# A fused cross-attention kernel on one core: all periods written out, dense weights tilted and split later

## The chip, the cores and the metric

The kernel runs on one core of one Trainium2 chip. The metric is the device time of the launch in microseconds (us); the time before is the median of three runs.

## The reference

For each of 32 batches, `x` is 256 x 256 and `ctx` is 120 x 256, all in float32. Two layers follow each other:

```python
# layer 0: cross attention with 16 heads of 16, then a feed-forward block
qn = layer_norm(x, ln_q_g, ln_q_b)
q, k, v = heads(qn @ Wq + bq), heads(ctx @ Wk + bk), heads(ctx @ Wv + bv)
attn = softmax(q @ k.T / sqrt(16))
x1 = x + (attn @ v) @ Wo + bo
x2 = x1 + silu(layer_norm(x1, ln_ff_g, ln_ff_b) @ W1 + b1) @ W2 + b2      # W1 256 x 1024, W2 1024 x 256
# layer 1: linear attention over the same ctx, then a layer norm
Q, K = elu(x2), elu(ctx)
x3 = x2 + (Q @ (K.T @ ctx)) / (Q @ sum(K) + 1e-6)
out = layer_norm(x3, gamma, beta)
```

## The kernel before, in words

Every float32 operand of a large matmul is split into a high and a low part (`_hi`, `_lo`), and a product is three matmuls (high by low, low by high, high by high; `split_mm`, L321, and the lines L436, L529 of the feed-forward block). ACT makes the high parts, VectorE (DVE) or GpSimd (POOL) the low ones.

The five engines each run their own program, ordered by hand; semaphores tie them together. The unit of order is a *period*. In period n the engines work on six batches at once: `g` = n+1 is loaded and its row statistics are taken, `f` = n gets its projections to queries, keys and values (context transposed at L376, `project_kv`, `k_columns` L472, `x_columns`, `project_q`), `a` = n-1 its scores (L452), row maxima (DVE, L921), exponentials (ACT, L804) and products with the values (L559), `b` = n-2 its output projection, its second layer norm and the state of the linear attention, `d` = n-3 its feed-forward block (L436 up, L529 down), `e` = n-4 its linear attention and last layer norm. So period 0 has only a batch `f`, period 1 also an `a`, period 2 also a `b`, and the first use of W1 and W2 is in period 3.

`periods` (from L187) writes out the periods -1 to 5, runs a hardware loop of 12 turns with two periods each (6 to 29), and writes out 30 to 35. In the loop the counts that a wait compares with stand in registers.

SP issues all DMAs in program order. In a period it loads `g`'s context, copies the row maxima of `a` into `q_stack` (L281), loads `g`'s x, copies `f`'s queries into `q_stack` (three DMAs, L291) and then `f`'s keys into `k_stack` (six DMAs, L304); the scores of the next period wait for both copies. A wait of SP holds back every later DMA.

**The set-up of the weights** stands in period 0. The layer norms' gains and shifts are folded into the weights ("tilted"): for Wq by `query_tilt` (PE, L332, L333), `set_up_query` (DVE, L855, L860) and `wq_hi` (ACT, L769); for W1 by `ffn_tilt` (PE, L343, L344: a float32 product of W1 and b1 into the banks S 0 and 1), then `dense_lo` on DVE (L875: W1 scaled, plus that product), then `dense_hi` on ACT (L665 Wo, L668 W1, L671 W2) and the low parts on DVE (L879, L883, L885). `spread_rows` (PE, L351 to L354) spreads bias rows over the partitions, `dense_rows` (DVE, L890 to L893) copies them out in period 1, and the scores of the first `a` wait for that (`dense_set`). On PE, `ffn_tilt` and `spread_rows` follow `project_q` of period 0; on ACT and DVE the dense set-up stands at the end of period 0. The raw W1 lies in `act_f`, the raw W2 in `probs_all`, b1 in `probs`.

POOL begins with memsets: the identity, `k_stack` (L1142, L1146), then `v_aug`, `c_hi`, `c_lo` (L1148 to L1153, semaphore `fixed_set`). ACT waits for `fixed_set` ahead of its first `cT_hi` (L718), the first step of the key and value projection. Then POOL takes the first layer norm's factors (L1159 to L1167, semaphore `shift1`), which ACT's `xn` (L694) needs.

Of the kernel before, what the change touches and what calls it, by code (L numbers as in the profile page):

```python
# [31 lines left out]
def build(nc, x, ctx, Wq, bq, Wk, bk, Wv, bv, Wo, bo, W1, b1, W2, b2,  # L32
# [5 lines left out]
    H = 16  # L38
# [15 lines left out]
    with es:  # L54
# [63 lines left out]
        x2, q_phi = sb("x2", [P, QT, D]), sb("q_phi", [P, QT, D])  # L118
# [9 lines left out]
        b1_row = probs[0:1].rearrange("o h q -> o (h q)")[:, 4 * D:4 * D + FF]  # L128
        bq_row = aug[0:1, 0]
        w1_in = act_f[:].rearrange("p u (i n) -> p (u i n)", i=2).rearrange("p (k n) -> p k n", k=KD)  # L130
        w2_in = probs_all[:, H // 2:H].rearrange("p h q -> p (h q)").rearrange("p (c n) -> p c n", n=D)
# [9 lines left out]
        gain_loaded, wo_w1_loaded = sem("gain_loaded"), sem("wo_w1_loaded")  # L141
# [40 lines left out]
        SMALL_COUNT, DENSE_SMALL_COUNT, FIXED_COUNT = 16 * 3, 16 * 8, 3  # L182
# [3 lines left out]
        def periods(eng, period, set_up_projections=None):  # L186

            def line(n):  # L190
                return [Batch(m // 2, m % 2) if 0 <= m < B else None for m in (n + 1, n, n - 1, n - 2, n - 3, n - 4)]

            for n in range(-1, 6):
                period(eng, *line(n))
                if n == -1 and set_up_projections is not None:
                    set_up_projections()
            with eng.Fori(0, B // 2 - 4) as j:
                period(eng, Batch(j + 3, 1), Batch(j + 3, 0), Batch(j + 2, 1), Batch(j + 2, 0), Batch(j + 1, 1), Batch(j + 1, 0))
                period(eng, Batch(j + 4, 0), Batch(j + 3, 1), Batch(j + 3, 0), Batch(j + 2, 1), Batch(j + 2, 0), Batch(j + 1, 1))
            for n in range(B - 2, B + 4):  # L200
                period(eng, *line(n))
# [14 lines left out]

        def is_last(b):
            return b is not None and isinstance(b.half, int) and number(b) == B - 1

        @block.sync  # L220
        def _(sp):
# [36 lines left out]
            sp.dma_start(b1_row, b1.rearrange("(a d) -> a d", a=1)).then_inc(dense_small_loaded, 16)  # L258
# [14 lines left out]
            def period(sp, g, f, a, b, d, e):  # L273
                new = g is not None and not (isinstance(g.half, int) and g.half == 0)
                if new:
                    load_c(g)
                if a is not None:

                    for ready, part, src in ((maxT_hid, 0, maxT_hi), (maxT_split, 1, maxT_lo)):
                        sp.wait_ge(ready, done(a))  # L280
                        sp.dma_start(q_stack[96 + 2 * part:98 + 2 * part, a.slot].bitcast(F32),  # L281
                                     src[:].bitcast(F32)).then_inc(max_stacked, 16)
                if new:
                    load_x(g)
                if f is not None:
# [7 lines left out]
                if f is not None:  # L293
# [7 lines left out]
                    for part, src in enumerate((k_hi, k_lo, k_hi)):  # L301
                        for ab in range(2):
                            r = 32 * part + DH * ab
                            sp.dma_start(k_stack[r:r + DH, ab].bitcast(F32), src[64 * ab:64 * ab + 64].bitcast(F32)  # L304
                                         ).then_inc(k_stacked, 16)
                if e is not None:
# [9 lines left out]
        def _(pe):  # L316
# [18 lines left out]
            def ffn_tilt():  # L335

                pe.wait_ge(wo_w1_loaded, 16 * 2)
                pe.wait_ge(dense_small_loaded, DENSE_SMALL_COUNT)
                pe.wait_ge(dense_spread, 1)
                for i in range(2):  # L340
                    n = slice(i * BANK, (i + 1) * BANK)
                    for k in range(KD):
                        nc.tensor.matmul(S[:, i], ff_tilt_wide[:, k], w1_in[:, k, n], start=(k == 0), stop=False)  # L343
                    last = nc.tensor.matmul(S[:, i], ff_tilt_row[:], b1_row[:, n], start=False, stop=True)  # L344
                last.then_inc(b1_ps, 1)

            def spread_rows():

                pe.wait_ge(dense_spread, 1)
# [115 lines left out]
            def k_columns(f, a, e):  # L465
# [5 lines left out]
                for g in range(KD):  # L471
                    last = nc.tensor.transpose(X[:, 1, g * LK:(g + 1) * LK], k_rows[:, g * P:(g + 1) * P], ident[0:LK, 0:LK])  # L472
# [16 lines left out]
            def x_columns(f):  # L489
                pe.wait_ge(xn_set, done(f))  # L490
                pe.wait_ge(k_split, done(f))
# [72 lines left out]
            def period(pe, g, f, a, b, d, e):  # L564
# [42 lines left out]
                if f is not None:  # L607
                    k_columns(f, a, e)
# [13 lines left out]
                if f is not None:  # L622
                    x_columns(f)
                up(3)
# [3 lines left out]
                if f is not None:  # L628
# [3 lines left out]
                    if is_first(f):  # L632
                        ffn_tilt()
# [24 lines left out]
        def _(act):  # L658
# [3 lines left out]
            def dense_hi():  # L662
                act.wait_ge(wo_w1_loaded, 16 * 2)
                act.wait_ge(dense_small_loaded, DENSE_SMALL_COUNT)
                nc.scalar.copy(wo_hi[:], wqkvo_in[:, 3]).then_inc(dense_hid, 1)  # L665
                act.wait_ge(w1_set, 1)
                for k in range(KD):
                    nc.scalar.copy(w1_hi[:, k], w1_in[:, k]).then_inc(dense_hid, 1)  # L668
                act.wait_ge(w2_loaded, 16)

                nc.scalar.activation(w2_hi[:], w2_in, ACT.Identity, scale=0.5).then_inc(dense_hid, 1)  # L671

            def period(act, g, f, a, b, d, e):
# [48 lines left out]
                if e is not None:  # L722
                    act.wait_ge(qpT_ps, done(e))
                    wait(act, la_ps, QT * number(e))
                    columns_hi(qpT_hi, 1).then_inc(qpT_hid, 1)
                if f is not None:
                    act.wait_ge(kv_rows_ps, done(f))
# [8 lines left out]
                    act.wait_ge(shift1, done(f))  # L736
                    wait(act, xT_ps, number(f))
                    normalise(0, xn, xs[:, f.slot]).then_inc(xn_set, 1)
# [13 lines left out]
                if f is not None:  # L752
# [4 lines left out]
                    for g_ in range(KD):  # L757
                        nc.scalar.activation(k_hi[:, g_], X[:, 1, g_ * LK:(g_ + 1) * LK], ACT.Identity,
                                             bias=cols[:, 1, g_:g_ + 1]).then_inc(k_hid, 1)
                if not is_last(d):  # L760
# [3 lines left out]
                if f is not None:  # L764
                    act.wait_ge(xT_ps, done(f))
                    wait(act, q_ps, number(f))
                    if is_first(f):
                        act.wait_ge(wq_set, 1)
                        nc.scalar.copy(wq_hi[:], wq_raw[:]).then_inc(wq_hid, 1)  # L769
# [17 lines left out]
                if f is not None:  # L787
# [3 lines left out]
                    if is_first(f):  # L791
                        dense_hi()
# [26 lines left out]
        def _(dve):  # L819
# [52 lines left out]
            def dense_lo():  # L872
                dve.wait_ge(b1_ps, 1)
                for k in range(KD):
                    last = V.scalar_tensor_tensor(out=w1_in[:, k], in0=w1_in[:, k], scalar=cols[:, 5, k:k + 1],  # L875
                                                  in1=S[:, 0:2].rearrange("p b n -> p (b n)"), op0=ALU.mult, op1=ALU.add)
                last.then_inc(w1_set, 1)
                dve.wait_ge(dense_hid, 1)
                V.tensor_tensor(wo_lo[:], wqkvo_in[:, 3], wo_hi[:].bitcast(F32), ALU.subtract)  # L879
                dve.wait_ge(w1_set, 1)  # L880
                for k in range(KD):
                    dve.wait_ge(dense_hid, 2 + k)
                    V.tensor_tensor(w1_lo[:, k], w1_in[:, k], w1_hi[:, k].bitcast(F32), ALU.subtract)  # L883
                dve.wait_ge(dense_hid, 4)
                V.scalar_tensor_tensor(out=w2_lo[:], in0=w2_in, scalar=0.5, in1=w2_hi[:].bitcast(F32), op0=ALU.mult,  # L885
                                       op1=ALU.subtract)
# [130 lines left out]
            def period(dve, g, f, a, b, d, e):  # L1017
                if is_last(e):
# [5 lines left out]
                    return  # L1024
                if e is not None:
# [35 lines left out]
                if f is not None:  # L1061
# [3 lines left out]
                    for c in range(KD):  # L1065
                        last = V.scalar_tensor_tensor(out=k_lo[:, c], in0=X[:, 1, c * LK:(c + 1) * LK],
# [3 lines left out]
                    if is_first(f):  # L1070
                        set_up_query()
# [14 lines left out]
                if f is not None:  # L1086
                    dve.wait_ge(xT_hid, done(f))
                    lo_part(xT_lo[:], bank(1), xT_hi[:]).then_inc(xT_split, 1)
                    if is_first(f):
                        spread_dense()  # L1090
# [173 lines left out]
```

## Time and profile before

| | |
|---|---|
| median of three runs | 947.58 us (945.89 to 948.71) |
| the profiled execution's own time | 947.57 us |
| its span in the trace | 945.8 us |
| PE busy | 902.0 us (95%) |
| DVE, ACT, POOL busy | 675.7, 578.9, 557.9 us |

Between the span and the time of the same execution lie 1.8 us. A busy PE is a row of overlapping matmuls, so its busy share tells that something was in it and not that it ran at its best; what tells more is where it waited, and at which clock it ran. Times in the rows are us from the start of the span.

### The profile page before, as it was taken

To read this page: it belongs to the slowest core of one execution; us is meant where nothing else is said; L and a number is where in the kernel's file an instruction comes from. 1 tells how busy PE (TensorE), PEld (TensorE's weight loads), DVE (VectorE), ACT (ScalarE), POOL (GpSimd) and SP (SyncE) were. 2 spreads that over 40 slices of the span, in tenths; PEclk is the share of its full clock that TensorE was granted. 3 is DMA by queue.
4 is the path that set the end of the run, shared out by engine and by line. 5 is a ranking of instruction groups with operands and counts; after the bars stand their busy time and mean duration, and the time that the engine had idled before them with its cause. 6 is when DMAs were issued, how large, how long until landed. Compare 5 with 4: busy or idle time off the path is not lost.

```text
span 945.8 us, 23681 instructions
## 1 busy us (share of the span) xinstructions
PE 902.0 (95%) x7646; PEld 821.8 (87%) x7646; DVE 675.7 (71%) x1546; ACT 578.9 (61%) x1259; POOL 557.9 (59%) x911
## 2 busy tenths in 40 slices
PE   4778999999999999999999999999999999999996
PEld 2457999999999999999999999999999999998885
DVE  4455777777777777777777777777777777777756
ACT  2345666666766666667666666676666666766542
POOL 5102456665676666666765656667566566666556
PEclk9678999999999999999999999999999999999998
DMA  5344432344444324444443334444333444443100
GB/s 166 49 73 62 68 55 60 63 67 78 78 73 67 60 58 64 68 78 78 67 69 58 60 58 76 78 78 61 69 60 56 66 77 78 78 64 51 26 12 34
DMA packets 56176, 62.36 MB, mean 66 GB/s; under 512 B 8006, under 2 KB 43595, under 8 KB 56140
## 3 DMA queue, kind: packets, MB, share of 16 engines
q1 hardware_dynamic: 56140, 61.91, 38.2%
q8 instruction: 19, 0.31, 0.2%
q14 instruction: 17, 0.14, 0.1%
HBM read 15.48 MB, written 8.39 MB: 25 GB/s over the span
## 4 chain that ended last, share of the span: by engine, by line
PE 82%; DVE 9%; issue 4%; ACT 2%; POOL 1%; DMA 1%; SPq 0%; DVEq 0%; POOLq 0%; ACTq 0%
PE X L529 17%; PE X L321 16%; PE X L436 15%; PE S L545 7%; PE X L559 6%; PE S L321 5%; PE S L452 5%; PE X L360 4%; DVE neg_max L921 3%; PE S L398 3%; PE S L360 2%; PE X L376 1%; DVE stats L897 1%; DVE act_f L929 1%; DVE x L1077 1%
## 5 line engine op out<-in xcount | busy, mean ns | idle before, releaser
L1204 POOL TENSOR_TENSOR a_lo<-act_f,a_hi 128x512 fp32r<-128x512 f32 x128 | 164.1, 1294 | 177.7 <-ACT a_hi L684 177.7
L804 ACT ACTIVATE probs_all<-S 120x512 f32<-120x512 f32 x256 | 135.4, 605 | 30.6 <-PE S L545 30.6
L436 PE MATMUL X<-hT_lo,w_hi 128*128 128x256 f32 x512 | 148.1, 289 | 0.0
L529 PE MATMUL X<-w_lo,a_hi 128*128 128x256 f32 x512 | 145.2, 284 | 0.0
L690 ACT ACTIVATE th<-X 128x512 f32<-128x512 f32 x128 | 75.9, 593 | 112.1 <-PE X L436 112.1
L436 PE MATMUL X<-hT_hi,w_lo 128*128 128x256 f32 x512 | 142.8, 279 | 0.0
L436 PE MATMUL X<-hT_hi,w_hi 128*128 128x256 f32 x512 | 142.7, 279 | 0.0
L529 PE MATMUL X<-w_hi,a_lo 128*128 128x256 f32 x512 | 142.4, 278 | 0.0
L529 PE MATMUL X<-w_hi,a_hi 128*128 128x256 f32 x512 | 142.4, 278 | 0.0
L921 DVE TENSOR_REDUCE neg_max<-S 128x8 f32<-128x960 f32 x128 | 141.3, 1146 | 0.6 <-PE S L452 0.6
L929 DVE SCALAR_TENSOR_TENSOR act_f<-th,X 128x512 f32<-128x512 f32 x128 | 87.0, 679 | 34.1 <-ACT th L690 34.0
L1159 POOL TENSOR_SCALAR var_eps<-mv 128x2 f32<-128x2 f32 x95 | 18.4, 194 | 152.3 <-DVE mv L904 149.7
L436 PEld LDWEIGHTS X<-hT_hi,w_lo 128*128 128x128 f32 x512 | 96.5, 189 | 0.0
L529 PEld LDWEIGHTS X<-w_lo,a_hi 128*128 128x128 f32 x512 | 96.5, 188 | 0.0
L436 PEld LDWEIGHTS X<-hT_lo,w_hi 128*128 128x128 f32 x512 | 96.2, 188 | 0.2 <-DVE act_f L929 0.2
L529 PEld LDWEIGHTS X<-w_hi,a_lo 128*128 128x128 f32 x512 | 96.3, 188 | 0.0
L529 PEld LDWEIGHTS X<-w_hi,a_hi 128*128 128x128 f32 x512 | 96.2, 188 | 0.0
L436 PEld LDWEIGHTS X<-hT_hi,w_hi 128*128 128x128 f32 x512 | 96.0, 188 | 0.0
L684 ACT CAST a_hi<-act_f 128x512 fp32r<-128x512 f32 x128 | 79.1, 618 | 0.2 <-DVE act_f L929 0.2
L545 PE MATMUL S<-q_stack,k_stack 100*120 100x256 f32 x512 | 78.0, 284 | 0.7 <-DVE hT_lo L908 0.4
L452 PE MATMUL S<-k_stack,q_stack 96*128 96x240 f32 x512 | 72.6, 286 | 3.6 <-DMA k_stack<-k_hi 2.2
L1162 POOL TENSOR_TENSOR rstd<-var_eps,minus_half 128x2 f32<-128x2 f32 x95 | 69.9, 736 | 8.9 <-POOL var_eps L1159 2.0
(174 smaller groups left out, 2426.4 us busy)
## 6 DMA issues: line engine op xcount, KB each, us to landing
q_stack<-q_hi SPq DMA_DIRECT2D x64, 256.0 KB, 5.2
xs<-in_x_dram SPq DMA_DIRECT2D x32, 256.0 KB, 2.7
q_stack<-q_lo SPq DMA_DIRECT2D x32, 256.0 KB, 7.0
out_dram<-x_tiles SPq DMA_DIRECT2D x31, 256.0 KB, 2.1
k_stack<-k_hi SPq DMA_DIRECT2D x128, 60.0 KB, 4.3
cs<-in_ctx_dram SPq DMA_DIRECT2D x32, 120.0 KB, 2.1
k_stack<-k_lo SPq DMA_DIRECT2D x64, 60.0 KB, 4.1
act_f<-in_L_xattn_W_dram SPq DMA_DIRECT2D x1, 1024.0 KB, 8.3
```

The lines of the kernel that those rows point to most:

```text
L321: last = nc.tensor.matmul(out_, stat(c, s), mov(c, m), start=(i == 0), stop=(i == len(parts) - 1))
L436: last = nc.tensor.matmul(o, (w1_hi, w1_lo)[s][:, c, m * P:(m + 1) * P], (hT_hi, hT_lo)[v][:, c], start=(n == 0), stop=(n == len(parts) - 1))
L452: last = nc.tensor.matmul(S[:, p // 2, (p % 2) * LQ:(p % 2) * LQ + 2 * LK], q_stack[0:96, a.slot, p, t * P:(t + 1) * P], k_stack[0:96, :, ...
L529: last = nc.tensor.matmul(X[:, 0, t * D:(t + 1) * D], (a_hi, a_lo)[s][:, u, lo:lo + P], (w2_hi, w2_lo)[v][:, 2 * u + i], start=(u == 0 and ...
L545: last = nc.tensor.matmul(S[0:LK, p % 4, ab * LQ:(ab + 1) * LQ], k_stack[0:100, ab, p], q_stack[0:100, a.slot, p], start=True, stop=True)
L684: nc.scalar.copy(a_hi[:, u], act_f[:, u]).then_inc(a_hid, 1)
L690: nc.scalar.activation(th[:, u % 2], X[:, 2 + u % 2], ACT.Tanh, scale=0.5).then_inc(th_set, 1)
L804: nc.scalar.activation(probs[:, 2 * p:2 * p + 2], S[0:LK, p % 4].rearrange("k (h q) -> k h q", h=2), ACT.Exp).then_inc(probs_set, 1)
L921: V.tensor_reduce(neg_max[:, t].rearrange("p (a m) -> p m a", a=2)[:, pairs], S[:].rearrange("p b n -> p (b n)").rearrange("p (m n) -> p m ...
L929: V.scalar_tensor_tensor(out=act_f[:, u], in0=th[:, u % 2], scalar=1.0, in1=X[:, 2 + u % 2], op0=ALU.add, op1=ALU.mult).then_inc(act_set, 1)
L1162: G.tensor_tensor(rstd[:, i], var_eps[:, i], minus_half[:], ALU.pow).then_inc(rstd_sem, 1)
L1204: G.tensor_tensor(a_lo[:, u], act_f[:, u], a_hi[:, u].bitcast(F32), ALU.subtract).then_inc(a_split, 1)
```

## The change

All periods are written out, without the loop. The set-up of the dense weights is taken apart: Wo's stays in period 0, W2's split goes to period 1 (ACT after the keys' high part, DVE at the end of the period), W1's tilt and split go to period 2: `ffn_tilt` on PE between `x_columns` and `max_columns`, into the banks X 2 and 3 in place of S 0 and 1; the tilt on DVE after the maxima's low part; the split on ACT and DVE after the queries' parts. `linear_state` of the first `b` now waits for the tilt to be read (`w1_set`). W2 is loaded into a buffer shared with `th`, `x2` and `q_phi`, and b1 is loaded in period 1. In period 0, `x_columns` goes ahead of `k_columns` (which takes another bank), the query set-up and `xn` go ahead of the keys' steps on DVE and ACT, and SP copies keys before queries. POOL sets `v_aug`, `c_hi` and `c_lo` before `k_stack`.

```diff
-        th = sb("th", [P, 2, BANK])
+        late = sb("late", [P, 2 * BANK + 2 * QT * D])
+        th = late[:, 0:2 * BANK].rearrange("p (u n) -> p u n", u=2)
...
+        b1_row = x3_tiles[0:1, 1:3].rearrange("o i t e -> o (i t e)")
+        w2_in = late[:].rearrange("p (c n) -> p c n", n=D)
...
-            for n in range(-1, 6):
+            for n in range(-1, B + 4):
                 period(eng, *line(n))
...
-            with eng.Fori(0, B // 2 - 4) as j:
-                period(eng, Batch(j + 3, 1), Batch(j + 3, 0), Batch(j + 2, 1), Batch(j + 2, 0), Batch(j + 1, 1), Batch(j + 1, 0))
-                period(eng, Batch(j + 4, 0), Batch(j + 3, 1), Batch(j + 3, 0), Batch(j + 2, 1), Batch(j + 2, 0), Batch(j + 1, 1))
-            for n in range(B - 2, B + 4):
-                period(eng, *line(n))
...
@@ SP, period @@
+                if a is not None and is_first(a):
+                    sp.wait_ge(proj_set, 1)
+                    sp.dma_start(b1_row, b1.rearrange("(a d) -> a d", a=1)).then_inc(b1_loaded, 16)
...
+                    for copy in (copy_keys, copy_queries) if is_first(f) else (copy_queries, copy_keys):
+                        copy()
...
@@ PE @@
+            def ffn_tilt(f):
+                pe.wait_ge(v_copied, done(f))
+                pe.wait_ge(b1_loaded, 16)
                 pe.wait_ge(dense_spread, 1)
...
+                        nc.tensor.matmul(X[:, 2 + i], ff_tilt_wide[:, k], w1_in[:, k, n], start=(k == 0), stop=False)
...
             def linear_state(b, d, f):
...
+                if is_first(b):
+                    pe.wait_ge(w1_set, 1)
...
                 if f is not None:
+                    if is_first(f):
+                        x_columns(f)
                     k_columns(f, a, e)
...
-                if f is not None:
+                if f is not None and not is_first(f):
                     x_columns(f)
+                if b is not None and is_first(b):
+                    ffn_tilt(f)
                 up(3)
...
                     project_q(f)
                     if is_first(f):
-                        ffn_tilt()
                         spread_rows()
...
@@ ACT, period @@
                 if f is not None:
+                    if is_first(f):
+                        normalise_x()
+                        act.wait_ge(wq_set, 1)
+                        nc.scalar.copy(wq_hi[:], wq_raw[:]).then_inc(wq_hid, 1)
                     act.wait_ge(kv_rows_ps, done(f))
...
+                if a is not None and is_first(a):
+                    w2_high()
                 if not is_last(d):
                     gate(1)
...
                     columns_hi(q_hi, 1).then_inc(q_hid, 1)
                     if is_first(f):
-                        dense_hi()
+                        wo_high()
+                if b is not None and is_first(b):
+                    w1_high()
...
@@ DVE, period @@
+                    if is_first(f):
+                        set_up_query()
+                        x_low()
...
                     last.then_inc(k_split, 1)
                     if is_first(f):
-                        set_up_query()
+                        spread_dense()
...
                     lo_part(maxT_lo[:], S[0:H, 0, 0:LQ], maxT_hi[:]).then_inc(maxT_split, 1)
+                if b is not None and is_first(b):
+                    w1_tilted()
...
                     if is_first(f):
-                        dense_lo()
+                        wo_low()
+                if b is not None and is_first(b):
+                    w1_low()
...
                     mean_variance(0, stat1, mv1, g)
+                if a is not None and is_first(a):
+                    w2_low()
...
@@ POOL @@
+            G.memset(v_aug[:], 0.0).then_inc(fixed_set, 1)
+            pool.wait_ge(fixed_set, 1)
...
+            pool.wait_ge(fixed_set, FIXED_COUNT)
             G.memset(k_stack[:].bitcast(F32), 0.0).then_inc(k_fixed, 1)
...
             pool.wait_ge(k_fixed, 9)
-            G.memset(v_aug[:], 0.0).then_inc(fixed_set, 1)
...
```

## Rows read from the trace of the kernel before

**Rows 1.** PE's own waits, 115 to 840 us: who was waited for, total, times, longest.
```profile
PE X L321 <- DVE xT_lo L908: 0.2, 1, 0.2
```
**Rows 2.** PE's order of time, first transposes of periods 4, 5, 6, 30, 31: start, length.
```profile
113.59 0.42 PE L376 MATMUL X<-ident,cs 120*128 120x120 f32 x2
...
140.94 0.42 PE L376 MATMUL X<-ident,cs 120*128 120x120 f32 x2
...
167.91 0.42 PE L376 MATMUL X<-ident,cs 120*128 120x120 f32 x2
...
819.30 0.42 PE L376 MATMUL X<-ident,cs 120*128 120x120 f32 x2
...
846.33 0.42 PE L376 MATMUL X<-ident,cs 120*128 120x120 f32 x2
```
**Rows 3.** DMA queues, 300 to 840 us: packets of PE's instruction queue, MB, share.
```profile
q8 instruction: 1, 0.02, 0.0%
```
**Rows 4.** The chain that ended last, 16 to 50 us: start, length, piece.
```profile
16.46 0.98 ACT xn L694 x2
...
21.10 0.61 DVE xT_lo L908
...
21.84 2.90 PE X L321 x12
24.75 2.89 PE S L343 x4
...
28.68 1.91 PE S L343 x4
30.60 1.07 PE S L344 x2
31.69 2.48 DVE act_f L875 x2
...
36.09 1.91 ACT w_hi L671
...
41.73 2.93 PE X L321 x6
...
47.58 2.13 DVE neg_max L921 x2
```
**Rows 5.** POOL's order of time, first layer norm of batch 0.
```profile
13.40 0.19 POOL L1167 TENSOR_SCALAR shift<-mean_rstd 128x2 f32<-128x2 f32 x1 [0.19 <-POOL mean_rstd L1164]
```
**Rows 6.** DVE's order of time; in brackets the idle time before and its releaser.
```profile
12.27 0.41 DVE L908 TENSOR_TENSOR cT_lo<-X,cT_hi 128x240 fp32r<-128x240 f32 x1 [0.76 <-ACT cT_hi L718]
...
62.98 0.41 DVE L908 TENSOR_TENSOR cT_lo<-X,cT_hi 128x240 fp32r<-128x240 f32 x1 [3.99 <-ACT cT_hi L718]
```
**Rows 7.** PE's order of time in periods 0 and 1.
```profile
18.71 0.63 PE L360 MATMUL X<-ident,xn 128*128 128x128 f32 x4 [1.88 <-DVE k_lo L1066]
...
31.58 1.13 PE L351 MATMUL S<-x_tiles,bv_wide 128*128 128x256 f32 x4
...
35.25 0.66 PE L376 MATMUL X<-ident,cs 120*128 120x120 f32 x2
```
**Rows 8.** Busy time by stretch: length, PE, PEld, DVE, ACT, POOL (counts), granted clock, DMA.
```profile
20.20:26.90 6.70, 5.06 (x15) 3.74 (x16) 2.84 (x8) 1.69 (x4) 0.00 (x0) 0.50 0.00 0
27.00:33.70 6.70, 6.70 (x19) 2.87 (x18) 2.01 (x2) 0.00 (x0) 0.00 (x0) 1.00 1.01 133
```
**Rows 9.** DMA issues, 0 to 60 us: count, KB each, median us to landing.
```profile
q_stack<-q_lo SPq DMA_DIRECT2D x2, 256.0 KB, 7.1
```
**Rows 10.** SP's order of time in period 0: the keys' first issues.
```profile
28.22 1.23 SPq L304 DMA_DIRECT2D k_stack<-k_hi  x2
```
**Rows 11.** ACT's order of time in periods 1 and 2.
```profile
51.87 0.59 ACT L660 CAST xT_hi<-X 128x512 fp32r<-128x512 f32 x1 [4.24 <-PE X L360]
...
82.93 4.03 ACT L804 ACTIVATE probs_all<-S 120x512 f32<-120x512 f32 x8 [0.39 <-PE S L545]
```
**Rows 12.** PE's order of time in period 2, where the change puts the tilt.
```profile
76.98 0.39 PE L485 MATMUL S<-ident,neg_max 128*16 128x128 f32 x2 [1.80 <-DVE neg_max L921]
```

More of the change, by code:

```diff
@@ L218, in is_last, with k_bank @@
             return b is not None and isinstance(b.half, int) and number(b) == B - 1
+        def k_bank(f):
+            return 2 if is_first(f) else 1
         @block.sync
@@ L273, in period, with copy_queries @@
             def period(sp, g, f, a, b, d, e):
[L274 to L284, printed above, removed]
-                if f is not None:
+                def copy_queries():
                     if b is not None:
@@ L292, in period, with copy_keys @@
                                      ).then_inc(q_stacked, 16)
-                if f is not None:
+                def copy_keys():
                     if is_first(f):
@@ L305, in period @@
                                          ).then_inc(k_stacked, 16)
+                new = g is not None and not (isinstance(g.half, int) and g.half == 0)
+                if new:
+                    load_c(g)
+                if a is not None and is_first(a):
+                    sp.wait_ge(proj_set, 1)
+                    sp.dma_start(b1_row, b1.rearrange("(a d) -> a d", a=1)).then_inc(b1_loaded, 16)
+                if a is not None:
+                    for ready, part, src in ((maxT_hid, 0, maxT_hi), (maxT_split, 1, maxT_lo)):
+                        sp.wait_ge(ready, done(a))
+                        sp.dma_start(q_stack[96 + 2 * part:98 + 2 * part, a.slot].bitcast(F32),
+                                     src[:].bitcast(F32)).then_inc(max_stacked, 16)
+                if new:
+                    load_x(g)
+                if f is not None:
+                    for copy in (copy_keys, copy_queries) if is_first(f) else (copy_queries, copy_keys):
+                        copy()
                 if e is not None:
@@ L471, in k_columns @@
                 for g in range(KD):
-                    last = nc.tensor.transpose(X[:, 1, g * LK:(g + 1) * LK], k_rows[:, g * P:(g + 1) * P], ident[0:LK, 0:LK])
+                    last = nc.tensor.transpose(X[:, k_bank(f), g * LK:(g + 1) * LK], k_rows[:, g * P:(g + 1) * P], ident[0:LK, 0:LK])
                 last.then_inc(k_ps, 1)
@@ L490, in x_columns @@
                 pe.wait_ge(xn_set, done(f))
-                pe.wait_ge(k_split, done(f))
+                if not is_first(f):
+                    pe.wait_ge(k_split, done(f))
                 rows_to_columns(X[:, 1], xn).then_inc(xT_ps, 1)
@@ L725, in period, with normalise_x @@
                     columns_hi(qpT_hi, 1).then_inc(qpT_hid, 1)
+                def normalise_x():
+                    act.wait_ge(shift1, done(f))
+                    wait(act, xT_ps, number(f))
+                    normalise(0, xn, xs[:, f.slot]).then_inc(xn_set, 1)
                 if f is not None:
+                    if is_first(f):
+                        normalise_x()
+                        act.wait_ge(wq_set, 1)
+                        nc.scalar.copy(wq_hi[:], wq_raw[:]).then_inc(wq_hid, 1)
                     act.wait_ge(kv_rows_ps, done(f))
@@ L735, in period @@
                     last.then_inc(v_copied, 1)
-                    act.wait_ge(shift1, done(f))
-                    wait(act, xT_ps, number(f))
-                    normalise(0, xn, xs[:, f.slot]).then_inc(xn_set, 1)
+                    if not is_first(f):
+                        normalise_x()
                 if a is not None:
@@ L1024, in period, with x_low @@
                     return
+                def x_low():
+                    dve.wait_ge(xT_hid, done(f))
+                    lo_part(xT_lo[:], bank(1), xT_hi[:]).then_inc(xT_split, 1)
                 if e is not None:
@@ L1065, in period @@
                     for c in range(KD):
-                        last = V.scalar_tensor_tensor(out=k_lo[:, c], in0=X[:, 1, c * LK:(c + 1) * LK],
+                        last = V.scalar_tensor_tensor(out=k_lo[:, c], in0=X[:, k_bank(f), c * LK:(c + 1) * LK],
                                                       scalar=cols[:, 1, c:c + 1], in1=k_hi[:, c].bitcast(F32), op0=ALU.add,
@@ L1085, in period @@
                     maxima(a, 1, 1)
[L1086 to L1090, printed above, removed]
+                if f is not None and not is_first(f):
+                    x_low()
                 if d is not None and not is_last(d):
```

61 lines of the change are left out of this document (28 added, 33 removed).

## The prediction

> **What bounds the kernel now.** I read PE's own waits first, because PE is the engine that is never free. Over 725 us in the middle it waited once, for 0.2 us [rows 1]. There only the length of PE's own instruction stream counts, and work moved between other engines there changes nothing. So the change can act in two places: in the loop, if the loop itself costs PE something, and in the first periods, where PE waits.
>
> For the first I take the starts of the periods [rows 2]. The loop's 24 periods run from 167.91 to 819.30, that is 651.39 us or 27.14 each. Period 30, written out and with the same work, takes 846.33 - 819.30 = 27.02. The written-out periods 4 and 5 take 27.35 and 26.97, 27.16 on average; the first of them still follows the start-up.
>
> For the second I take the chain that ended last, over the first 50 us [rows 4]. There the reader is to see that the end of `project_q` (21.84 + 2.90 = 24.74) is followed by PE's tilt of W1 (to 31.67), the tilt on DVE (to 34.17), the splits of W1 and W2 (36.09 + 1.91 = 38.00 on ACT, a DVE step behind it), and only then by the second batch's key and value projection at 41.73. None of it is needed before period 3.
>
> Durations come from one execution of 947.57 us, whose span is 945.8: 1.8 us lie around it. It stands at the median of the runs (947.58), so a sum made against it needs no shift.
>
> **Part A, the start.** I follow period 0 in the new order.
> - Key and value projection: DVE's `cT_lo` starts at 12.27 after 0.76 us of idling for ACT's `cT_hi` [rows 6], which waited for POOL's late memsets. With those first, `cT_lo` starts at 11.5; the matmuls start some 0.15 after its 0.41 and take 2.93 [rows 4, 6], so 12.1 to 15.0. POOL does the same memsets in sum, so `shift1` still comes at 13.40 + 0.19 = 13.6 [rows 5]; the wait added on POOL has only the `k_stack` memsets behind it, which SP needs some 5 us later.
> - `xn`, now ahead of the keys' copies on ACT, runs 13.6 to 14.7 (0.98 [rows 4]). PE's transposes of x follow the projection: 0.63 in the row [rows 7], up to twice that at the low clock, so to about 15.9; the transposes of k, which wait for ACT's `wq_hi` and `k_rows`, are no longer: to 16.5. Then ACT's `k_hi` and `xT_hi` (0.6 each [rows 11]) to 17.8 and DVE's `xT_lo` (0.61 [rows 4]) to 18.4. The query set-up on DVE and ACT lies beside this. `project_q` starts at 18.5 in place of 21.84, and ends at 21.4 at the low clock (2.90) or about 20.2 at the high one.
> - Then only `spread_rows`. It took 35.25 - 31.58 = 3.7 us [rows 7], mostly at the full granted clock (1.00, 2.4 GHz, from 27 to 33.7; 0.50, 1.2 GHz, from 20.2 to 26.9 [rows 8]). All at full clock I put 3.1, all at half clock 6.2. So it ends between 23.3 and 27.6; I take 26.0, about 5 us at a clock that rises on the way as in the row of before.
> - The next projection started 6.5 us after PE's transposes of the second context (35.25 to 41.73) because ACT and DVE were in the splits. Without them it is transposes 0.66, one ACT step 0.37, one DVE step 0.41 and hand-overs: 1.6 us. So it starts at 27.6 in place of 41.73: **-14.1 us**, bounds -12.5 (all at half clock) and further.
> - What is late next: the copies for the first scores. SP now issues six key copies, 0.61 each [rows 10], before the queries: from 19.0, when the keys are split, to 22.7, and the queries' third copy at 24.0. That lands 7.1 us later [rows 9], at 31.1. The first scores, four matmuls, take about 1.0 (an estimate between the four transposes' 0.63 [rows 7] and twice that), so the maxima can start no earlier than 32.2 in place of 47.58 [rows 4]: the gain is capped at -15.4. By the projection the maxima start at 33.5, so the copies are just hidden, by about 1.3 us.
>
> W2's split in period 1 I cost at nothing: ACT idles 4.24 us ahead of `xT_hi` [rows 11] and gets 1.91 us there [rows 4]; DVE idles 3.99 us ahead of period 2's `cT_lo` [rows 6] and gets about 2.4, as long as the tilt's 2.48 on as many words [rows 4]. Uncovered, they would cost 1.9 and 2.4. SP's load of b1 waits for a semaphore set 20 us before and is one issue; it delays `q_stack`'s maxima by nothing, as those wait for ACT anyway.
>
> **Part B, the tilt in period 2.** Positions are those of the trace of before; the shift of A comes off both sides. PE idled 1.80 us ahead of the transposes of the maxima at 76.98 [rows 12], so `ffn_tilt` starts at 75.2. At full clock it takes 2 x (1.91 + 1.07) = 5.96 [rows 4], at half clock twice that, 11.9 (its first pair, 2.89 in the rows, stood mostly in the half-clock stretch). So the maxima's transposes, and `project_q` and `hidden_columns` queued behind them on PE, come at 81.2 instead of 76.98: +4.2; at half clock +10.2. DVE's tilt (2.48) then lies beside `project_q` and the transposes of the hidden rows, with at most a few tenths over. `linear_state`'s new wait for it holds back the transposed scores on PE, but those wait for `hT_lo`, behind the same tilt on DVE. ACT's split (1.91) stands directly ahead of `kv_hi` and the exponentials, which waited only 0.39 [rows 11]: +1.5. DVE's low part ends about a us after it and covers itself under the first exponentials; if not, +1. In return `project_q` may run at full clock behind an unbroken PE, -0.8. Sum 4.2 + 1.5 = 5.7, I take **+5.5**, bounds +4.9 and +11.7. Period 3 is short of slack, so nothing of it is regained.
>
> **Part C, no loop.** Period 30's 27.02 against 27.14: 24 x 0.115 = **-2.8 us**. Bounds from the other written-out periods: 26.97 gives -4.1, the mean of periods 4 and 5, 27.16, gives +0.5, and 27.35 gives +5.0. I take the row that has neither loop nor start-up before it.
>
> The loop's 540 us saw one packet on PE's instruction queue [rows 3], so its code stayed on the chip and a turn's end cost 54.28 - 54.04 = 0.24 us. The Trainium skill, "Runtime: NRT & Kernel Launch", section "Instruction fetch mechanics", says that prefetch is purely sequential and that a taken branch whose target lies outside a window of two pages stalls for a fetch. That would make the unrolling worth far more than 0.24 us a turn; the row of the queue shows no such fetch here. Were one hidden in the turn's end all the same, it could be no longer than 54.28 - 2 x 26.97 = 0.34 us, and the sum of all parts would be -12.7 instead of -11.4.
>
> **Sum.** -14.1 + 5.5 - 2.8 = -11.4. Span 945.8 - 11.4 = 934.4, time 947.6 - 11.4 = **936.2 us**.
>
> **The rivals.**
> 1. *The tilt runs cold.* `spread_rows` and `ffn_tilt` both run at half clock, because the stretch that raised it is gone or comes in pieces. For it: from 20 to 27 us PE was three quarters busy at 0.50 [rows 8]. Against: an unbroken PE got 1.00 right after. -12.5 + 11.7 - 2.8 = -3.6: 944.0.
> 2. *The loop cost nothing.* Written-out periods take 27.16 as periods 4 and 5 did: -14.1 + 5.5 + 0.5 = -8.1: 939.5. This is also the case where that half of the change doesn't do what it says.
> 3. *Everything overlaps better.* The start goes to the cap of the copies, the tilt to its lower bound, periods to 26.97: -15.4 + 4.9 - 4.1 = -14.6: 933.0.
> 4. *The longer program is fetched too slowly, and the kernel gets slower.* In the written-out part each engine must be fed new code for all of 24 more periods; the place is PE's order of time, as gaps within a period that no semaphore ends. It decides from (14.1 - 5.5) / 24 = 0.36 us a period above the loop's, 27.50. The worst row, 27.35, would give 943.8; at 27.7, 24 x 0.56 = 13.4, it is 947.6 - 8.6 + 13.4 = 952.4. Against it: period 30 ran on fetched code in 27.02.
>
> **How the numbers follow.** Forecast 0.64, rival 1 0.10, rival 2 0.13, rival 3 0.09, rival 4 0.04. Range: 933.0 to 943.0, from rival 3 to near rival 1; some 0.05 is left out on the fast side and 0.1 above. About 0.3% (2.8 us) is what a measurement can tell from no change: faster means under 944.7. That holds in the forecast, rivals 2 and 3 and half of rival 1: 0.91; same 0.05 from the rest of rival 1; slower 0.04.
>
> **What would show it.** Right: the second projection starts near 27.6, PE's transposes of period 2 near 48; the tilt stands in period 2 with about 6 us between the transposes of x and of the maxima; exponentials of period 2 some 5.5 us late against their own period; periods 6 to 29 all at 27.0. Wrong: first scores that wait for `q_stack`, PE at 0.50 in the tilt, ACT or DVE late in period 2 because of W2, periods over 27.2. If the full amount of A appears again later as PE's waits in period 3, the step "nothing is regained or lost" is the one that failed.

## The result, and the profile after

The changed kernel takes **932.06 us** (median of four runs, 930.40 to 933.36) against 946.74 for the kernel before on the same chip: ratio 0.984, 95% interval 0.982 to 0.987, 14.7 us faster. The forecast was 936.2 with a range of 933.0 to 943.0: the direction was right, the gain 3.3 us larger than forecast, and the time lies 0.9 us below the range. The profiled execution is the fastest of the four (930.40, span 928.6).

From the page of the kernel after (engines: busy time, share, instructions):

```profile
PE 893.5 (96%) x7646; PEld 817.6 (88%) x7646; DVE 673.9 (73%) x1546; ACT 578.1 (62%) x1259; POOL 557.6 (60%) x911
```

The work is the same (as many matmuls, 7646). Where the time went is read from the first transposes of each period in PE's order of time, as in [rows 2]. Kernel before, periods 1, 2 and 3:

```profile
35.25 0.66 PE L376 MATMUL X<-ident,cs 120*128 120x120 f32 x2
...
61.97 0.42 PE L376 MATMUL X<-ident,cs 120*128 120x120 f32 x2
...
87.58 0.43 PE L376 MATMUL X<-ident,cs 120*128 120x120 f32 x2
```

Kernel after, periods 1, 2, 3, 6, 30 and 31:

```profile
24.05 0.43 PE L385 MATMUL X<-ident,cs 120*128 120x120 f32 x2
...
46.86 0.43 PE L385 MATMUL X<-ident,cs 120*128 120x120 f32 x2
...
73.59 0.42 PE L385 MATMUL X<-ident,cs 120*128 120x120 f32 x2
...
153.78 0.43 PE L385 MATMUL X<-ident,cs 120*128 120x120 f32 x2
...
801.38 0.42 PE L385 MATMUL X<-ident,cs 120*128 120x120 f32 x2
...
828.37 0.42 PE L385 MATMUL X<-ident,cs 120*128 120x120 f32 x2
```

The differences between the two lists of starts add up to the whole:

| stretch | before | after | difference | forecast |
|---|---|---|---|---|
| up to period 2 | 61.97 | 46.86 | -15.11 | -14.1 (A) |
| period 2 | 25.61 | 26.73 | +1.12 | +5.5 (B) |
| periods 3, 4, 5 | 80.33 | 80.19 | -0.14 | 0 |
| periods 6 to 29 | 651.39 | 647.60 | -3.79 | -2.8 (C) |
| period 30 | 27.02 | 26.99 | -0.03 | 0 |
| 31 to the end | 99.47 | 100.23 | +0.76 | 0 |
| sum | 945.8 | 928.6 | -17.2 | -11.4 |

By these two executions the miss is 5.8 us, by the medians 3.3. Three quarters of the first (4.4) stand in one row: period 2, which holds the tilt. Period 2 also differs from one trace to the next, in the kernel before (25.61, and 24.60 in run 2) as in the changed one (26.73 to 28.5, run 10).

### The profile page after: what moved, and what is told of

It reads as the page before. It is cut to its first block, busy times and chain, and to the rows that moved or that the text cites. A ratio compares the mean times of both kernels' runs of the same rounds, so it can differ in the third digit from the quotient of the medians.

```text
span 928.6 us, 21799 instructions
## 1 busy us (share of the span) xinstructions
PE 893.5 (96%) x7646; PEld 817.6 (88%) x7646; DVE 673.9 (73%) x1546; ACT 578.1 (62%) x1259; POOL 557.6 (60%) x911
## 4 chain that ended last, share of the span: by engine, by line
PE 89%; DVE 4%; ACT 2%; issue 2%; POOL 1%; DMA 1%; SPq 1%; POOLq 0%; DVEq 0%; ACTq 0%
PE X L541 19%; PE X L445 18%; PE X L328 17%; PE S L557 7%; PE X L571 6%; PE S L461 6%; PE S L328 5%; PE X L369 5%; PE S L407 3%; PE S L369 2%; PE X L385 1%; DVE neg_max L953 1%; POOL k_stack L1195 1%; PE S L494 1%; DMA q_stack<-q_lo 1%
## 5 line engine op out<-in xcount | busy, mean ns | idle before, releaser
L707 ACT ACTIVATE late<-X 128x512 f32<-128x512 f32 x128 | 75.8, 592 | 112.7 <-PE X L445 112.7
L961 DVE SCALAR_TENSOR_TENSOR act_f<-late,X 128x512 f32<-128x512 f32 x128 | 87.1, 681 | 36.2 <-ACT late L707 36.0
L461 PE MATMUL S<-k_stack,q_stack 96*128 96x240 f32 x512 | 70.1, 279 | 3.6 <-DMA q_stack<-q_lo 1.6
```

The lines of the kernel that those rows point to most:

```text
L461: last = nc.tensor.matmul(S[:, p // 2, (p % 2) * LQ:(p % 2) * LQ + 2 * LK], q_stack[0:96, a.slot, p, t * P:(t + 1) * P], k_stack[0:96, :, ...
L707: nc.scalar.activation(th[:, u % 2], X[:, 2 + u % 2], ACT.Tanh, scale=0.5).then_inc(th_set, 1)
L961: V.scalar_tensor_tensor(out=act_f[:, u], in0=th[:, u % 2], scalar=1.0, in1=X[:, 2 + u % 2], op0=ALU.add, op1=ALU.mult).then_inc(act_set, 1)
```

## The experiments

All times are medians; each group of runs had its own runs of the kernel before (947.9, 947.8, 948.4 and 948.3 us), and the ratios are against those. The changed kernel has two medians, 932.06 and 933.15 (run 10), so a difference of about a us from it says nothing.

**1 and 2: the loop alone.** The changed kernel with the loop of [rows 2] put back:

```diff
-            for n in range(-1, B + 4):
+            for n in range(-1, 6):
...
+            with eng.Fori(0, B // 2 - 4) as j:
```

> The changed kernel with the loop of 12 turns put back; all the rest as changed. If the loop costs what the two traces show between the starts of periods 6 and 30 (651.39 us with it, 647.60 without), it is 3.8 us slower than the changed kernel: about 935.8. If that difference came from the new start (buffers, order) and not from the loop, it stays near 932 and its periods 6 to 29 take 26.98 on average. The forecast's step C said 2.8.

Measured 935.76 (ratio 0.987, 0.986 to 0.989): 3.7 slower than the changed kernel, 2.6 by its second median. And the kernel before with nothing but the loop written out:

> The kernel before with only the loop written out. If the loop's price stands by itself, periods 6 to 29 fall from 27.14 to 26.98 and the time from about 946.7 to 943. The rival that longer programs are fetched too slowly would show 27.2 or more a period and 948 or more. If the loop's removal and the new start only work together, it stays within 1 us of before.

Measured 944.06 (0.996, 0.995 to 0.997): 3.8 faster than before. Taken away alone or put back alone, the loop is worth about the same: 2.6 to 3.8 us by the medians, 3.6 (651.39 to 647.84) and 4.7 (652.28 for 647.60) by periods 6 to 29 of the traces. The longer program is fetched (38 packets on PE's instruction queue from 280 to 820 us of the kernel after, against one in [rows 3]), and the written-out periods still take 26.98 (26.99 in run 2).

**3: the tilt left out.**

```diff
                 if b is not None and is_first(b):
-                    ffn_tilt(f)
+                    pe.wait_ge(b1_loaded, 16)
...
-                    last = V.scalar_tensor_tensor(out=w1_in[:, k], in0=w1_in[:, k], scalar=cols[:, 5, k:k + 1],
-                                                  in1=X[:, 2:4].rearrange("p b n -> p (b n)"), op0=ALU.mult, op1=ALU.add)
-                last.then_inc(w1_set, 1)
+                dve.sem_inc(w1_set)
```

> The changed kernel with the tilt of W1 left out (PE's product and DVE's scaling; W1 is split as it was loaded, so the layer norm's gain and shift and b1 are missing from the result). It measures the price of the tilt in period 2. Theory 1 (the tilt keeps its price, and period 2 gained elsewhere from the full clock): PE's 5.8 us stood over a gap of about 3.3 us that DVE's maxima set, and DVE's 2.4 stood ahead of the last step before the exponentials, so 3 to 4.5 us go: 927.5 to 929. Theory 2 (the tilt cost only the 1.1 us by which period 2 grew, the rest was covered): about 931. The forecast had 5.5 us in all, of which 1.5 is ACT's split that stays: 928.

Measured 931.58 (0.983, 0.982 to 0.985): no difference to the changed kernel that can be measured, and period 2 took 27.08 us, *more* than with the tilt. First PE's order of time in period 2 without the tilt, then its stretches (length; PE, PEld, DVE, ACT, POOL busy; granted clock; DMA):

```profile
57.21 0.63 PE L369 MATMUL X<-ident,xn 128*128 128x128 f32 x4
61.09 0.59 PE L494 MATMUL S<-ident,neg_max 128*16 128x128 f32 x2 [3.26 <-DVE neg_max L949]
```
```profile
57.70:61.00 3.30, 0.14 (x2) 0.00 (x0) 3.15 (x7) 0.59 (x1) 1.61 (x5) 0.88 0.00 0
61.00:66.50 5.50, 5.41 (x24) 4.90 (x24) 1.42 (x3) 2.44 (x6) 2.41 (x4) 0.50 0.19 55
66.50:74.50 8.00, 6.42 (x49) 3.85 (x48) 5.20 (x12) 6.93 (x13) 1.95 (x6) 0.76 0.75 111
```

Where the tilt had been, PE waits 3.26 us for DVE's maxima, and then `project_q`, the hidden rows and the state run at a granted clock of 0.50 (1.2 GHz). Theory 1 had the gap right (3.3) and missed what the gap does to the clock; theory 2 had the time (931), but not for its reason, as run 4 shows. The start of the exponentials on ACT tells more than the whole period, with the tilt (kernel after) and without it:

```profile
68.94 4.02 ACT L830 ACTIVATE probs_all<-S 120x512 f32<-120x512 f32 x8
```
```profile
68.80 4.05 ACT L830 ACTIVATE probs_all<-S 120x512 f32<-120x512 f32 x8
```

From period 2's own start that is 22.08 us with the tilt and 21.31 without it: 0.77 sooner. What stands behind it took 4.65 us with the tilt and 5.77 without, where the clock was down a second time (0.76 in the last row above). That second dip is not shown to come from the gap: programs with the tilt have it too (run 10).

**4: the gap filled with something else.** Still no tilt, but 24 matmuls with no use in its place:

```diff
+                    for m in range(24):
+                        nc.tensor.matmul(X[:, 2, 0:D], wq_hi[:, 0, 0:P], wq_hi[:, 0], start=True, stop=True)
```

> The tilt left out as in the run before it (so the gain, shift and b1 of that layer norm are missing from the result), and 24 small matmuls with no use put in its place, about 2.8 us at the full clock, as long as the gap that the maxima leave. Clock theory: without the tilt PE waits 3.3 us, the granted clock falls to half and the rest of period 2 runs at 1.2 GHz; filled, it stays at 2.4 GHz and period 2 falls from 27.1 to 24 to 25 us, the time to 929 or less. Rival (the tilt is simply covered by other engines): filling changes nothing, 931 to 932, and period 2 stays at 27.

Measured 929.23 (0.981, 0.980 to 0.983); period 2 took 25.41. The filler and the stretch behind it:

```profile
58.15 3.12 PE L642 MATMUL X<-wq_hi 128*128 128x256 f32 x24
61.57 0.39 PE L494 MATMUL S<-ident,neg_max 128*16 128x128 f32 x2 [0.30 <-DVE neg_max L952]
```
```profile
58.10:61.50 3.40, 3.17 (x27) 2.96 (x25) 3.22 (x8) 0.59 (x1) 1.54 (x5) 1.00 0.02 5
61.50:66.00 4.50, 3.45 (x26) 2.99 (x27) 2.10 (x5) 3.06 (x6) 2.50 (x4) 1.00 0.24 58
66.00:73.40 7.40, 5.96 (x48) 3.22 (x47) 4.58 (x11) 6.32 (x13) 1.97 (x6) 0.82 0.88 122
```
```profile
67.68 4.05 ACT L833 ACTIVATE probs_all<-S 120x512 f32<-120x512 f32 x8
```

The maxima's transposes stand as late as in run 3 (13.5 us into period 2), but what follows runs at 1.00 up to 66.0, and the exponentials begin 19.64 us in. So the clock is what the tilt pays back: up to the exponentials it costs 2.4 us at an unbroken clock (22.08 against 19.64; 2.8 by the medians), and by keeping PE busy it saves the 1.7 us (21.31 against 19.64; 2.3 by the medians, whose intervals overlap a little) that its absence costs. Behind the exponentials the second dip stands here too, and takes the same 5.77 us as in run 3. Four of the five times (928.75 to 929.53) lie below all of run 3's (930.96 and more), which speaks against the rival that filling changes nothing; the 24 to 25 us and the 929 of the clock theory were missed narrowly.

**5: the tilt twice.** `for i in range(2)` in `ffn_tilt` becomes `for i in (0, 1, 0, 1)`.

> The changed kernel with PE's product for the tilt made twice in period 2. After the first one no gap is left (the maxima are done), so at the full clock the second costs its own length, 5.8 us: about 938. If the granted clock falls to half under it, up to 11 us: 943. If there is cover left, as theory 2 says, under 4: 936 or less.

Measured 938.42 (0.990, 0.989 to 0.992): 6.4 more, and period 2 took 32.67 us for 26.73. Without cover the product costs its full length, at the full clock (four halves of 1.88 + 1.12 to 1.98 + 1.12 in its rows). So the cover is one gap and no more, as expected.

**6: the same gap in the kernel before.** 18 useless matmuls in period 2, where PE waited 2.2 us for the keys' copy.

> The kernel before, with 18 small matmuls with no use in period 2, where PE waited 2.2 us for the copy of the keys. Clock theory: PE no longer falls to half clock there, the output projection and the second scores run at 2.4 GHz, and period 2 falls from 25.6 to 22.5 to 24 us, the time by 1.5 to 3 us, to about 945. Rival (the clock has no part): 18 matmuls last 2 to 3.8 us, so it is the same or up to 1.6 us slower.

Measured 947.65 against 947.79 (ratio 1.000, 0.999 to 1.001): nothing, so my expectation (1.5 to 3 us) was wrong. Its trace is of the fastest of its eleven executions (945.58). In it the clock stayed up and period 2 took 24.08 us for 25.61; its wait ahead of the maxima, to be held against the 1.80 of [rows 12]:

```profile
75.03 0.39 PE L485 MATMUL S<-ident,neg_max 128*16 128x128 f32 x2 [3.17 <-DVE neg_max L924]
```
```profile
61.20:71.80 10.60, 10.13 (x76) 8.60 (x72) 6.18 (x14) 4.35 (x12) 0.08 (x1) 1.00 0.57 75
```

PE reaches the maxima earlier and waits longer. That the filler kept the clock up is not shown: run 2's trace, the same program as the kernel before in these periods and without a filler, has the full clock there too, the same gap, and a period 2 of 24.60:

```profile
76.23 0.59 PE L480 MATMUL S<-ident,neg_max 128*16 128x128 f32 x2 [3.17 <-DVE neg_max L916]
```
```profile
62.71:73.00 10.29, 8.25 (x58) 6.52 (x54) 6.07 (x14) 4.25 (x12) 0.00 (x0) 1.00 0.51 67
```

Why the shorter period 2 of the trace is not found in the median stays open. But this is the number that the forecast lacked: at the full clock the gap ahead of the maxima is 3.2 us in the old order too, and only 1.8 at half clock.

**7: the keys late.** Three extra copies on SP ahead of period 1's keys.

> The changed kernel with three extra small copies issued ahead of period 1's keys on SP, 0.6 us each, so that the keys land 1.8 us later and PE's wait of 1.0 us in period 2 grows to about 2.8, a little more than in the kernel before. Clock theory: the granted clock falls to half after that wait, the output projection and part of the tilt run at 1.2 GHz, and period 2 grows by 4 to 8 us: 936 to 940. Rival (only the wait itself counts): 1.8 us or less, 934 at most.

Measured 933.23 (0.985, 0.983 to 0.987), about a us. PE's wait grew to 1.89 and not to 2.8, the clock stayed at 1.00 up to the tilt, and the miss of 4 to 8 us is mine: this wait did not bring the clock down. Run 8 has a longer one.

**8: the order of the first copies.** `copy_queries` ahead of `copy_keys` in period 0, as before.

> The changed kernel with SP's order in period 0 as before: queries, then keys. In the changed kernel the first scores waited 1.6 us for the last copy of the queries. If the copies set that point, queries first means keys from 23.7 to 27.4 and landed 4 to 6 us later, 31.5 to 33 in place of 30.7: 1 to 2 us slower, 933 to 934. If the projection sets it, as the forecast's step A had it, no difference: 932.

Measured 934.07 (0.986, 0.984 to 0.988). PE's longest wait in period 1, first in the kernel after, then here (total, times, longest):

```profile
PE S L461 <- DMA q_stack<-q_lo: 1.6, 1, 1.6
```
```profile
PE S L461 <- DMA k_stack<-k_hi: 3.8, 1, 3.8
```

The copies set the first scores in both; the new order saves some 2 us of waiting. The forecast had them "just hidden". Of the 2.0 us in time, or 0.9 by the second median, not all is this wait: the second keys came late too. In period 2 PE waited 2.13 us for them, the clock fell in the stretch behind, and the period took 28.14:

```profile
54.68 1.16 PE L461 MATMUL S<-k_stack,q_stack 96*128 96x240 f32 x8 [2.13 <-DMA k_stack<-k_hi]
```
```profile
54.00:58.60 4.60, 3.92 (x24) 3.93 (x25) 4.29 (x7) 1.23 (x4) 0.00 (x0) 0.72 0.09 27
```

**9: W1's tilt back in period 0.**

```diff
                     if is_first(f):
+                        ffn_tilt(f)
                         spread_rows()
...
                         wo_low()
+                        w1_tilted()
+                        w1_low()
```

> The changed kernel with W1's tilt and split back at the end of period 0 (b1 is loaded before the periods for it); W2's later split, the new order of period 0 and the written-out periods stay. By step A, the second projection then waits for PE's tilt (6 to 8 us), DVE's (2.4) and the splits behind it, some 9 us, less the 1.6 for which the first scores wait for the copies anyway, and period 2 gets back the 2.8 that the tilt costs there: about 5 us slower than the changed kernel, 937. If the move of W1 were worth what the sum of the forecast says, all of A less B, it would be 940.

Measured 937.13 (0.988, 0.987 to 0.990): 4 to 5 slower by the medians, as expected, and 6 to 7 by the spans of the traces. Period 2 got back 1.9 us (24.80 for 26.73) and not 2.8. So, if the effects add up, which no run shows, of the 14.7 us the loop gives some 3 to 4 and W1's move 4 to 5; the rest, some 6 us, is W2's move and the new order of period 0 together, of which only SP's order was tried alone (run 8, 1 to 2 us). The chain of waits in this kernel shows the old road back in its place:

```profile
21.29 2.96 PE X L350 x4
...
27.21 1.06 PE X L351 x2
...
28.30 2.48 DVE act_f L910 x2
```

**10 to 12: a second look, and filled gaps.**

> The changed kernel once more, for a second profile of it on the chip that runs the next three. If the granted clock's dips in periods 1 and 2 fall elsewhere in another execution, period 2 is not 26.7 again but up to 28.5, as in the profile of the same program with the loop, and that is what spreads the times from 930.4 to 933.4. If period 2 is 26.7 again, the spread is elsewhere.

The changed kernel once more: 933.15 (0.985, 0.983 to 0.986), and period 2 was 26.73 again. My expectation, 28.5, was wrong; of the 1.2 us between the two spans 0.9 stands at the start of period 30 and the rest behind it. But 28.5 is real: with the loop kept (run 1), with the keys late (7) and with the earlier copies below (13), period 2 took 28.49 to 28.50. The exponentials begin 22.1 us in as in the kernel after, but behind them stand 6.4 us in place of 4.65, with the clock down, as in this row of run 1:

```profile
69.00:76.70 7.70, 6.74 (x50) 4.15 (x48) 4.47 (x11) 5.99 (x12) 2.38 (x6) 0.63 0.90 119
```

Why the clock falls there in some of the profiled executions and not in others stays open.

> The changed kernel with 6 matmuls with no use in period 1 and 8 in period 2, each ahead of the first scores, where PE waits for the copies. Clock theory: period 1 gets to the full clock some us earlier and the late dip of period 2 becomes rarer: 930 to 931. Rival (the waits in the start are set by DVE and DMA, whatever PE's clock): 932, as filling a gap in the kernel before changed nothing.

> The changed kernel with useless matmuls in five gaps of PE: after the keys' transposes in periods 0 (8), 1 (7) and 2 (9), after the hidden rows' transposes in period 2 (10), and ahead of its fifth transposed score (6). Clock theory: with no wait over a us left in periods 1 and 2, the granted clock stays at 2.4 GHz from period 1 on, period 2 stays under 26.5 in every execution, and the time is 928 to 930 with less spread. Rival: 932 or, as 40 matmuls are added, more.

Measured 931.79 (0.983, 0.982 to 0.985) and 931.50 (0.982, 0.981 to 0.984). Neither differs from the changed kernel (0.984 and 0.985) by more than the intervals, and the 928 to 930 of the clock theory is missed: with five gaps filled PE still waited 1.5 us for the queries' last copy, and period 2 was 26.76. In the trace of run 11 period 1 did get shorter, 20.75 us for 22.81, as the clock rose in it (0.51 in the kernel after over the same times):

```profile
32.00:45.80 13.80, 10.61 (x76) 7.19 (x75) 9.98 (x16) 7.78 (x13) 2.48 (x2) 0.88 0.34 69
```

But period 2 had the late dip (27.99) and gave 1.3 of it back; and with the five gaps of run 12 the clock of period 1 stayed at 0.52. Why the one filling raised it and the other not is open.

**13 and 14: the copies earlier, and PE's steps with them.** First the copies alone:

```diff
+                        sp.wait_ge(q_split if part == 2 or not is_first(f) else q_hid, done(f))
...
+                            act.dma_start(k_stack[r:r + DH, ab].bitcast(F32), k_hi[64 * ab:64 * ab + 64].bitcast(F32)
```

> The changed kernel with the first batch's copies earlier: two of the six key copies are issued by ACT, which idles there, and the two copies of the queries' high part wait for that part alone. If the last copy of the queries is what starts period 1's scores (PE waited 1.6 us for it in the changed kernel), it is issued some 1.3 us sooner and the scores start at 29.3 to 29.6 in place of 30.7: 930.5 to 931.5. If PE's own steps set that point, no change: 932 to 933.

Measured 932.81 (0.984, 0.982 to 0.986). The scores did start 0.83 us earlier (29.90 for 30.73), but in this trace period 2 took 28.49, and nothing is left. Then POOL's layer norm ahead of the `k_stack` rows, and ACT's x ahead of its keys:

```diff
-            periods(pool, period)
+            periods(pool, period, set_key_rows)
```

> The same, and POOL takes the first layer norm's factors ahead of the last eight memsets of k_stack, and ACT takes the transposed x before the keys in period 0. The first xn then starts at about 11.2 in place of 13.7, project_q 1 to 2 us sooner, and keys and queries are copied 1 to 2 us sooner: another 1 to 2 us, 929 to 930.5. If the rest of the start is set by PE at half clock and not by copies, under 0.5 us of it is left: as the run before.

Measured **929.78** (0.981, 0.980 to 0.983), 18.5 us below the kernel before and 2.3 to 3.4 below the two medians of the changed one, whose second interval (0.983 to 0.986) it doesn't touch; it overlaps the first (0.982 to 0.987). Period 2 started at 45.46 (46.86 in the kernel after) and took 26.73. That the time hit the expectation is in part luck: of the 3.3 us between this trace and the one before it, 1.8 are that period 2 had no late dip here; it began only 0.7 sooner. PE still waits for the queries:

```profile
PE S L461 <- DMA q_stack<-q_lo: 2.1, 1, 2.1
```

## Why the prediction was right in sign and short in size

**Part A, -14.1 forecast, -15.1 measured.** The steps held: `cT_lo` at 10.91 (11.5 forecast), `project_q` at 18.09 (18.5), W2's split in ACT's and DVE's idle time with no one waiting for it. `spread_rows` ended sooner (24.1 for 26.0) and the second projection began at 25.37 for 27.6. What failed is the sentence that the copies are "just hidden": they became the bound. The chain of waits of the kernel after:

```profile
18.53 0.66 SPq L293
...
23.07 0.60 SPq L279
...
23.72 6.88 DMA q_stack<-q_lo
...
30.73 0.70 PE S L461 x4
31.46 1.16 DVE neg_max L953
```

The maxima start at 31.46 where the cap of the forecast said 32.2 and [rows 4] had 47.58; 1.0 of those 16.1 us is lost again in period 1, most of which PE ran at half clock (0.51 from 32 to 45.8). In the kernel before the clock was back at 1.00 from 57.7, in the last 4 us of that period. So the cap was priced to 0.7 us, and what was wrong is that it would not bind.

**Part B, +5.5 forecast, bounds +4.9 to +11.7, +1.1 measured.** This is the step that failed, in its first sentence: "PE idled 1.80 us ahead of the transposes of the maxima at 76.98 [rows 12], so `ffn_tilt` starts at 75.2." That gap is read from an execution in which PE ran the stretch before it at half clock:

```profile
68.00:74.60 6.60, 6.33 (x29) 6.33 (x30) 5.04 (x10) 0.79 (x3) 0.00 (x0) 0.50 0.06 19
```

In run 2, the same program up to period 5, that stretch ran at 1.00 and the gap was 3.17. In the kernel after, the same stretch and the tilt (57.04 to 62.87) ran at the full clock too:

```profile
46.86:57.00 10.14, 8.11 (x58) 6.55 (x55) 5.96 (x13) 4.24 (x12) 1.19 (x3) 1.00 0.46 64
57.00:62.90 5.90, 5.90 (x15) 1.91 (x14) 3.73 (x8) 0.59 (x1) 4.00 (x8) 1.00 0.00 1
```
```profile
57.04 1.88 PE L350 MATMUL X<-act_f,ff_tilt_wide 128*128 128x512 f32 x4
...
62.87 0.39 PE L494 MATMUL S<-ident,neg_max 128*16 128x128 f32 x2
```

Counted from period 2's own start, the tilt begins 10.2 us in, not 13.2. Of these 3.0 us about 1.2 is a shorter wait for the keys (0.99 for 2.16); the most of the rest is the clock, as the twelve matmuls of the output projection take 1.5 in place of 2.6. The tilt's own length, 5.8, was forecast rightly (5.96). Without it the maxima's transposes come 13.6 us in, behind a gap of 3.26 (run 3); it fills that gap and puts them 16.0 us in, 1.0 later than before (15.0) and not 4.2. Behind the tilt PE keeps the full clock (I had counted 0.8 for that as a perhaps), and the new wait of `linear_state` on DVE's tilt, which the forecast put at nothing, is 1.4 us; ACT, which sets the exponentials, is busy without a gap meanwhile. ACT's split ahead of the exponentials cost some 0.8 in place of 1.5, an estimate: the first transposed scores began at 67.54, before they were followed by the exponentials after 0.56, and now these began at 68.94. So the bounds of B were drawn around one clock for the rows of before, and I had asked at which clock the *tilt* would run, but not at which clock the *cover* had been measured. Runs 2, 3 and 6 show the larger gap (3.17, 3.26, 3.17 us), and run 4 what the clock behind it is worth. The size of +1.1 is that of two executions: against run 2's period 2 of 24.60 it would be +2.1, still under the bounds.

The Trainium skill, "TensorE: Matmul & The Clock Gate", section "HAM oscillation — how this bites in real kernels", says that gaps between batches of matmuls bring the engine back to half clock and that the next batch starts cold. Run 3 agrees (a gap of 3.26 us, then 0.50), in run 4, with the gap filled, the clock stayed at 1.00 up to 66.0, in run 7 a gap of 1.89 us was not followed by half clock, and in run 8 one of 2.13 us in part was (0.72).

**Part C, -2.8 forecast, -3.8 measured**, inside its bounds. Period 30 of before, at 27.02, was one row; the even and odd periods without the loop average 26.98. The rivals "the loop cost nothing" and "fetched too slowly" are out by runs 1 and 2. (In the second of them the forecast's 943.8 for periods of 27.35 is a slip: 947.6 - 8.6 + 5.0 is 944.0.)

**Nowhere in the sum** stood the end of the kernel, +0.8: the granted clock was 0.83 over the last 26.6 us, where it had been 0.86 over the last 25.7, that is, by an estimate from these means, some 9 us at half clock in place of 7. Rival 3 ("everything overlaps better", 0.09) has nearly the measured time, in part by luck: its start (-15.4) and its periods (-4.1) came about so, its tilt (+4.9) did not, and its sum, -14.6, agrees with the medians (-14.7) and not with the two traces (-17.2).

## What to carry to other kernels

A gap in which one engine waits is cover for moved work, but its size belongs to the clock at which the work ahead of it ran: read the granted clock of that stretch beside the gap before pricing anything with it, and in more than one execution. Work put into a gap of PE can pay for most of itself by keeping the clock for what follows (run 3 against run 4), and leaving it out can gain next to nothing. When a long set-up is moved off the start, price the next thing in line (here the copies behind it) as a likely bound and not as a remark.

## What was not expected of the hardware

- Leaving out 5.8 us of PE work (and 2.4 of DVE's) brought period 2's exponentials only 0.77 us sooner, as the clock fell to 0.50 after the gap that it left; with useless matmuls in the gap it was 2.4.
- Three times as much instruction traffic (61 packets on PE's queue for 19) cost nothing that these runs show: 26.98 us a period against 27.14 with the loop, whose code was fetched once.
- Period 2 of the changed kernel took 26.7 us in some profiled executions and 28.0 to 28.5 in others. In runs 1, 7, 11 and 13 the exponentials began 22.1 to 22.3 us in, as in the kernel after, and the clock behind them differed (1.00 with 4.65 us, 0.55 to 0.77 with 5.7 to 6.4); in run 8 it was the longer wait for the keys and the clock behind that wait.
